# Reordering projections and norm steps between the heads of an attention kernel

## What was changed

Three places of `projections_between` and one constant. In group 1 of kinds 0 and 3 the last quarter of the values, V(c, 3), stands ahead of the last output rows Y(f, 3) and the projections of group 3. In group 1 of kind 1 the values stand ahead of those projections, with the load of the next weights (WT) between them. In group 1 of kind 2 the norm steps stand after 4 and 8 steps instead of 6 and 10. In group 2 of kind 1 the rotary keys (KR) and the XI steps stand ahead of the queries P, the latents LAT 0 and the plain keys KU, which are now last. No instruction's work is changed.

```diff
-G1_AT = {1: (6, 12), 2: (6, 10)}
+G1_AT = {1: (6, 12), 2: (4, 8)}
...
         own = rows_of_group(n + 3)
         if kind in (0, 3):
             turned = [("WT", p)] if starts and kind == 3 else []
-            steps = turned + y[3] + own + quarters("V", c, 3) + ([("HS", f)] if ends else [])
+            steps = turned + quarters("V", c, 3) + y[3] + own + ([("HS", f)] if ends else [])
...
         values = quarters("V", c, 2) + quarters("V", c, 3)
         turned = [("WT", p)] if kind == 1 else []
-        ahead = own + values + turned if kind == 1 else values + turned + own
+        ahead = values + turned + own
...
             q, k = quarters("P", n + 4, 0), quarters("KU", n + 4)
             written = [("XI", f, t) for t in range(TT)] + [("IS", f)]
             if kind == 1:
-                return (quarters("LAT", p, 1) + quarters("LAT", p, 0) + q + keys[:4] + written + k + keys[4:])
+                return (quarters("LAT", p, 1) + keys[:4] + written + keys[4:] + q + quarters("LAT", p, 0) + k)
```

## The computation

```python
x = x + layernorm(attention1(layernorm(x)))      # 16 heads of 32, rotary on q and k, causal
# second layer, on xin = layernorm(x):
xr = rmsnorm(xin, ln1_w)
kv_d, q_d = xr @ kv_d_w, xr @ q_d_w              # "latents", 128 wide
k = concat(kv_d @ k_u_w, rope(xr @ rope_k_w))    # plain and rotary half of each head's key
q = concat(q_d @ q_u_w, rope(q_d @ rope_q_w))
v = kv_d @ v_u_w
h = xin + causal_softmax(q k^T / sqrt(32)) v @ o_w
out = x + layernorm(h + moe(rmsnorm(h, ln2_w)))
```

## Where the time went without the edit

| | before |
|---|---|
| median of 3 | 2346.83 us (2346.34 to 2353.82) |
| profiled execution, time | 2346.83 us |
| profiled execution, span | 2345.1 us |
| TensorE busy | 2117.6 us (90%) |
| VectorE busy | 1551.4 us (66%) |
| ScalarE busy | 1067.6 us (46%) |
| GpSimd busy | 1064.1 us (45%) |

### Its profile

The page is one execution under the profiler, slowest core; times in us unless marked ns, Lnnn a source line. Parts: engine busy times, 40 slices in busy tenths (PEclk is TensorE's granted clock), DMA queues, the critical chain, the costliest instruction groups (busy, mean ns, idle before and its releaser), DMA issues. The chain is left out here.

```text
span 2345.1 us, 38332 instructions
## 1 busy us (share of the span) xinstructions
PE 2117.6 (90%) x12880; PEld 1509.7 (64%) x12880; DVE 1551.4 (66%) x4272; ACT 1067.6 (46%) x2166; POOL 1064.1 (45%) x1092
## 2 busy tenths in 40 slices
PE   5799989999989999988999999898499899999993
PEld 4576565766656667665666756554367688888872
DVE  5676667676666767766777676664376556655557
ACT  2444454434554434454534345543243455555533
POOL 1455555455555454555454555544056133333322
PEclk9999989999989999998999999997799999999997
DMA  5545456554555655464656555342568788778896
GB/s 167 169 130 158 132 156 203 164 147 112 174 153 168 172 145 149 125 189 126 174 165 177 154 150 148 102 106 83 189 217 294 239 201 196 194 189 204 212 270 220
DMA packets 226527, 400.00 MB, mean 171 GB/s; under 512 B 25118, under 2 KB 95646, under 8 KB 222238
## 3 DMA queue, kind: packets, MB, share of 16 engines
q1 hardware_dynamic: 162590, 297.86, 43.1%
q0 software_dynamic: 17792, 39.99, 8.8%
q10 hardware_dynamic: 45952, 59.71, 7.1%
HBM read 147.85 MB, written 148.44 MB: 126 GB/s over the span
## 5 line engine op out<-in xcount | busy, mean ns | idle before, releaser
L939 DVE CUSTOM_DVE_ANT_0 unused<-score,mask 128x128 bf16<-128x128 f32 (+3 forms) x1024 | 468.3, 487 | 262.9 <-PE score L1171 245.2
L725 ACT ACTIVATE probs<-scoresT 128x512 f32<-128x512 f32 (+3 forms) x1024 | 426.6, 437 | 467.7 <-PE scoresT L1194 454.1
L1194 PE MATMUL scoresT<-stacks 97*128 97x256 f32 (+2 forms) x1024 | 398.9, 406 | 34.3 <-ACT probs L725 25.7
L639 POOL TENSOR_TENSOR probs<-probs 128x1536 f32<-128x1536 f32 (+1 forms) x128 | 374.8, 2928 | 34.4 <-PE out_ps L1208 25.0
L1171 PE MATMUL score<-stacks 96*128 96x256 f32 (+2 forms) x1024 | 348.7, 385 | 22.4 <-DVE rowmax L939 19.7
L628 POOL TENSOR_SCALAR_AFFINE_SELECT probs<-probs 128x512 f32<-128x512 f32 x256 | 163.8, 640 | 342.7 <-ACT probs L725 342.7
L1194 PEld LDWEIGHTS scoresT<-stacks 97*128 97x128 f32 x1024 | 195.8, 195 | 161.9 <-ACT probs L725 96.2
L1171 PEld LDWEIGHTS score<-stacks 96*128 96x128 f32 x1024 | 183.1, 194 | 156.3 <-issue 117.8
L1836 POOL DMA_INDIRECT h_summed<-y,goal x88 | 141.4, 1607 | 293.9 <-ACT y L1932 273.8
L956 DVE RECIPROCAL total<-sum_ps 128x128 f32<-128x128 f32 x256 | 236.3, 940 | 47.8 <-PE sum_ps L1219 42.6
L1233 PE MATMUL middle<-wo,outT 128*128 128x512 f32 x512 | 258.8, 597 | 0.0
(11 more groups left out here) (196 smaller groups left out, 4042.6 us busy)
## 6 DMA issues: line engine op xcount, KB each, us to landing
stacks<-parts SPq DMA_DIRECT2D x768, 128.0 KB, 2.4
x_slots<-mask ACTq DMA_DIRECT2D x56, 1032.0 KB, 4.9
xr<-x_slots SPq DMA_DIRECT2D x22, 1032.0 KB, 7.0
wturn<-parts_kept SPq DMA_DIRECT2D x7, 2048.0 KB, 8.9
raw<-in_gates SPq DMA_DIRECT2D x24, 512.0 KB, 3.9
raw<-in_ups SPq DMA_DIRECT2D x24, 512.0 KB, 4.9
raw<-in_downs SPq DMA_DIRECT2D x24, 512.0 KB, 5.7
normed<-in_L_attn_x SPq DMA_DIRECT2D x8, 1024.0 KB, 5.8
```

Source lines behind the costliest of these rows:

```text
L639: pool.tensor_tensor(probs[0][:, :, P * j:T], probs[0][:, :, P * j:T], probs[j][:, :, :], ALU.add)\
L725: act.activation(probs[j][:, h, 0:width], scoresT[:, u % ST_BANKS, first:first + width], ACT.Exp, scale=SCALE).then_inc(exp_done, 1)
L939: ins = dve.tensor_tensor_reduce(unused[t][:, :], score.bank(name)[:, first:first + width], mask[:, T - width:T], 1.0, MASKED, ALU.add, AL ...
L1194: pe.matmul(scoresT[:, u % ST_BANKS, 0:T - first], heads[0:ROWMAX + 1, 1, h, j * P:(j + 1) * P], heads[0:ROWMAX + 1, 0, h, first:T], start ...
```

## A guess before measuring

The prediction took TensorE's own stream in the sixteen attention passes as the bound. It summed -8 + 4 - 6 - 1 and +2 to -9 us, giving 2338 us, between 2320 and 2355.

## Measured

The kernel now needs 0.64% more time.

| | before | after |
|---|---|---|
| median | 2346.83 us (2343.95 to 2354.47, 7 runs) | 2364.48 us (2358.77 to 2368.32, 7 runs) |
| ratio after : before | | 1.0064 (95%: 1.0047 to 1.0082) |
| profiled execution, span | 2345.1 us | 2373.6 us |
| TensorE busy | 2117.6 us | 2125.7 us |
| attention, first to last group | 1541.1 us | 1548.9 us |

What follows compares the result with a forecast made beforehand.

Steps and rivals of the forecast that it cites:

- Moving the values ahead in kinds 0 and 3: Group 1 of kinds 0 and 3: placing the values earlier was booked at nothing.
- The 2.0 us wait of kind 1's transposes goes: Kind 1's key transposes waiting for GpSimd's rotation add: 4 x 2.0 = 8 us of waiting taken away.
- 4 us of new waits: Kind 1's plain keys, following their latents' copy and copied by ScalarE: 1 us exposed per pass, 4 us in all.
- Half of the clock's loss behind that wait comes back: Stretch behind kind 1's key-transpose wait, clock 0.88: shorter stops, if they bring back half the loss, save 6 us.
- the norm steps and the projections change places: Group 1 of kinds 1 and 2: this swap was claimed, with only 1 us less booked of a 9.4 us wait.
- 2 us cover all new collisions: Attention passes: new collisions of the moved steps were booked at +2 us.
- The gain of 1 us booked on the 9.4 us: Transposes of normalised rows waiting for ScalarE: 1 us less, since the last row step still stands behind the same filler.
- The earlier norm steps in kind 2 could block ScalarE's queue: Kind 2: later exponentials lengthen the transposed scores' stall 4 us in each of four passes, 2363 us; slower had 0.23.

## Afterwards

### Why the prediction was wrong

The main cause of the slower kernel is the first part of the change, the order in group 1 of kinds 0 and 3. Made alone it takes the kernel to 1.0084 of its time (1.0051 to 1.0116); with it alone undone the changed kernel is at 1.0019 (0.9997 to 1.0041), no longer clearly slower. In it the projections of group 3 have become the last work ahead of the transposes that read them, and TensorE stands still for 2.4 to 2.7 us in each pass of kind 0. A second loss, the values first in kind 1, is about made up for by the one real gain.

- **Moving the values ahead in kinds 0 and 3, booked at nothing.** This step failed, and it decided the sign. The transposes can only start after VectorE's rotation and GpSimd's addition of the last projections, and with the values gone nothing covers that chain. The trace after shows this in a row: VectorE 0.69, 0.41 and 0.41 us, GpSimd 1.26 us, TensorE idle 2.72 us; before, with the values in between, 0.22 us. It comes in four passes, 10.6 us in all, where 0.6 us stood before. Changing about only values and projections, with the output rows left first, gave the same 10.6 us and 1.0078 of the time. The prediction had described just this mechanism for kind 1's keys ("the last work ahead of the transposes is the second half of the rotary keys, whose rotation (VectorE, then GpSimd) nothing covers") and didn't apply it to the other line of the diff. No run parts kind 0 from kind 3: with this part alone kind 0's groups 1 and 2 grew by 9.8 us and kind 3's group 1 by 1.1.

- **The 2.0 us wait of kind 1's transposes goes, 8 us in all, and 4 us of new waits come.** Right. The waits of the transposes for GpSimd's addition to the rotary keys fell from 9.6 to 1.4 us, and two new ones came up in each pass, 0.5 us for the latents' copy and 0.4 us for the plain keys'. ScalarE's two copies of the plain keys end behind the first transposes. The timeline of TensorE and ScalarE after, in pass 5:

```profile
642.98 0.94 PE L1121 MATMUL middle<-wku,latT 128*128 128x128 f32 x6 [0.52 <-ACT latT L677]
...
644.21 0.60 PE L1137 MATMUL middle<-ident,qk 128*128 128x128 f32 x4
644.41 0.66 ACT L745 ACTIVATE qk<-middle 128x256 f32<-128x256 f32 x2 [1.48 <-PE middle L1121]
...
645.16 0.66 PE L1137 MATMUL middle<-ident,qk 128*128 128x128 f32 x4 [0.36 <-ACTq L747]
```

  Made alone, this part gave 0.9978 of the time (0.9953 to 1.0003), with the trace's attention part at 1531.2 us against 1541.1; 1.6 us of that lie in kind 0's group 1, which it doesn't touch, and 3.5 us in kind 2's group 1, all but 0.1 of it through the clock. It was the gain that was forecast, but one part of four.

- **Half of the clock's loss behind that wait comes back, 6 us.** In the groups that follow it, yes and more: kind 1's groups 2 and 3 and kind 2's group 0 lost 13.6 us to the halved clock before and nothing after. But in the changed kernel 10.2 us of loss stands in kind 1's group 1, which had none, and over the whole attention part the loss fell only from 58.0 to 54.3 us. The values first bring a new stop of 1.01 us there, for VectorE, whose rotations now come among the maxima; it stands close ahead of the stop for the normalised rows, which was there before. The timeline of TensorE after:

```profile
607.59 0.50 PE L1171 MATMUL score<-stacks 96*128 96x512 f32 x1 [1.01 <-DVE rowmax L939]
...
611.39 1.09 PE L1046 MATMUL middle<-ident,normed 128*128 128x128 f32 x4 [0.84 <-ACT normed L756]
```

  The Trainium skill ("TensorE: Matmul & The Clock Gate", section "What's actually happening") says that the array's clock follows how busy TensorE has recently been; this trace agrees in direction: 1.00 is granted from 602 to 609 us, in which the new stop lies (TensorE busy for 5.87 of 7 us), and 0.52, nearly the level of 1.2 GHz, from 609 to 616 us. But the same stop in other passes was followed by no dip. The prediction booked the loss as the property of one wait, and it isn't: with the 2.0 us wait taken away alone, 6.1 of the 8.2 us lost in kind 1's group 3 stayed.

- **In group 1 of kind 1 the norm steps and the projections change places, and 2 us cover all new collisions.** This step failed too. In the diff it is the values and the projections that change places there; the norm steps keep theirs, and the values had no term in the sum. Made alone, the values first in kind 1 gave 1.0054 of the time (1.0026 to 1.0083). In the changed kernel the score products wait 18.8 us for VectorE's maxima, against 11.4 before, so this collision alone is 7.4 us where 2 were booked: 3.9 of them came with the values first in kind 1 alone, 2.5 with the first part of the change alone. The gain of 1 us booked on the 9.4 us that the transposes of the normalised rows wait came to 0.4 us (9.0 after).

- **The earlier norm steps in kind 2 could block ScalarE's queue.** The prediction named this as the way to a slower kernel and gave it 4 us a pass, 2363 us in all. That this figure is near the measured 2364 is luck. The mechanism is there, and far smaller: a norm step waits 1.04 us for GpSimd's shift with four exponentials behind it, and TensorE stops once for 3.48 us. But before the change it stopped in kind 2's group 1 of that pass three times, for 3.3 us together; now it is 3.7 us, and over all passes this wait grew from 22.4 to 23.5 us, not by 16. ScalarE after, in pass 6:

```profile
697.03 0.57 ACT L806 ACTIVATE V<-middle 128x512 f32<-128x512 f32 x1
698.64 0.81 ACT L756 ACTIVATE normed<-rows,shift,rstd 128x512 f32<-128x512 f32 x1 [1.04 <-POOL shift L607]
699.36 2.25 ACT L725 ACTIVATE probs<-scoresT 128x512 f32<-128x512 f32 x4
```

  With these steps alone put back, the changed kernel measured 1.0044 of the time before, instead of 1.0064, and kind 2's group 1 took 6.8 us less over the four passes, all of it clock. The two intervals (1.0029 to 1.0058, 1.0047 to 1.0082) overlap, and the same group varies from 113.0 to 120.7 us among the kernels that have the old places, so it is not shown that these steps cost anything.

What stays open: part one alone measured 1.0084, more than the whole change (1.0064) less the rest (1.0019), but the intervals are wide enough to hold both. Each kernel was traced once, and one trace is good to some 5 us: group 1 of kind 2 took 114.3 to 120.7 us in the traces of six kernels that don't differ in it, 18.8 to 25.6 us of it clock. The traces also show less of the loss than the timed runs: 7.8 us in the attention part, against about 15. The profiled execution before, 2346.87 us, lies 4.7 us above the median of 31 later runs of that kernel (2342.17), which is a part of it. The 16.7 us of the profiled execution in the experts came in no other trace, and their cause is not known; without them it would stand at 2358.8 us, level with the fastest timed run of the changed kernel, so that some of its other executions may hold such a loss too.

### What to carry to other kernels

Where one order is walked by all engines, a step's place is judged by what stands between it and its reader: take the length of the chain on the other engines (here 2.8 us of VectorE and GpSimd) and see that as much TensorE work that doesn't need it stands behind the last product. When that rule explains the gain of one line of a diff, put every other moved line to the same test. And don't book a clock dip to one wait: ask which stops remain nearby, since the dip may only change its place.

### What the runs showed of the hardware

In the changed kernel the granted clock went from 1.00 to 0.52 behind a stop of TensorE of only 1.01 us, and the half clock took 3.4 us in that group; with the values first alone, the same stop was followed by this in one pass of four, and with the first part of the change alone the stops of 2.72 us in kind 0 left group 1 at full clock in two of the three later passes. And with the output rows put last in kinds 0 and 3, an 8 KB transfer issued 1.0 us behind the store of a 1024 KB block took 5.5 us to land, against 1.8 us in the same pass before, and kept TensorE idle for 3.55 us.
